# Five-layer graph convolution on one core: bias additions between the two message products, and part of the state's normalisation on ScalarE

### What is the reference?

```python
for i in range(DEPTH):                     # DEPTH = 5
    W = ssp(rbf @ fw1[i] + fb1[i]) @ fw2[i] + fb2[i]     # filters, one row of 128 per edge
    W = W * C[:, None]
    h = x @ lin1_w[i]
    msg = h[src] * W                                     # gathered rows times filters
    agg = jax.ops.segment_sum(msg, dst, num_segments=n) / denom
    x = x + ssp(agg) @ lin2_w[i] + lin2_b[i]
    mu = jnp.mean(x, axis=-1, keepdims=True)
    var = jnp.mean((x - mu) ** 2, axis=-1, keepdims=True)
    x = (x - mu) * jax.lax.rsqrt(var + 1e-05) * ln_g[i] + ln_b[i]
```

### Which lines change?

In a convolution layer's loop over the groups, VectorE's order becomes: product of half 0, bias addition of half 0 of the next group, product of half 1, slot back, bias addition of half 1. Before, both products came first, then the slot, then both additions. Between layers, the subtraction of the mean and the multiplication by the deviation (two VectorE operations over 128x3200) become 25 activations over 128x128 on ScalarE; VectorE computes `neg_mean` for them first and waits for them before its two remaining operations.

```diff
+                def scale_state():                      # ScalarE
+                    act.wait_ge(shift_full, 1)
+                    act.sem_inc(shift_full, -1)
+                    for t in range(TILES):
+                        ins = act.activation(y[:, t, :], u[:, t, :], ACT.Identity, scale=rstd[:, t:t + 1], bias=neg_mean[:, t:t + 1])
+                    ins.then_inc(scaled_full, 1)
...
                 with act.Fori(0, DEPTH - 1):
                     conv_edges(last=False)
+                    scale_state()
                 conv_edges(last=True)
...
-                def take_filters(l, g):
-                    for h in range(2):
-                        dve.wait_ge(filt_full, 1)
-                        dve.sem_inc(filt_full, -1)
-                        dve.tensor_tensor(msg_of(g, h)..., filt_ps[h]..., over_tiles(fb2[:, l, :], HALF), ALU.add).then_inc(filt_free, 1)
+                def take_filters(l, g, h):
+                    dve.wait_ge(filt_full, 1)
+                    dve.sem_inc(filt_full, -1)
+                    dve.tensor_tensor(msg_of(g, h)..., filt_ps[h]..., over_tiles(fb2[:, l, :], HALF), ALU.add).then_inc(filt_free, 1)
...
                         for g in range(GROUPS - 1):
                             rows_in(g)
                             messages(g, 0)
+                            take_filters(l, g + 1, 0)
                             messages(g, 1)
                             stage(g)
-                            take_filters(l, g + 1)
+                            take_filters(l, g + 1, 1)
                             if g + 2 < GROUPS:
                                 softplus_rest(g + 2)
...
                 with dve.Fori(0, DEPTH - 1) as l:
                     conv_edges(l, last=False)
+                    own(dve.scalar_tensor_tensor(neg_mean[:, :], mv[:, :, 0], -1.0, rstd[:, :], ALU.mult, ALU.mult))
+                    dve.sem_inc(shift_full, 1)
                     begin_conv(l + 1)
-                    own(dve.tensor_tensor(y[:, :, :], u[:, :, :], mv[:, :, 0:1].broadcast_to([P, TILES, D]), ALU.subtract))
-                    own(dve.tensor_tensor(y[:, :, :], y[:, :, :], over_nodes(rstd), ALU.mult))
+                    dve.wait_ge(scaled_full, 1)
+                    dve.sem_inc(scaled_full, -1)
                     own(dve.tensor_tensor(y[:, :, :], y[:, :, :], over_tiles(ln_g[:, l, :], TILES), ALU.mult))
                     own(dve.tensor_tensor(y[:, :, :], y[:, :, :], over_tiles(lb2[:, l + 1, :], TILES), ALU.add))
```

More of the change, by code:

```diff
@@ L240, in build @@
         agg_zero = sem("agg_zero")
+        scaled_full = sem("scaled_full")
         mean_full = sem("mean_full")
@@ L1336, in softplus_rest @@
                                                  ALU.max, ALU.add).then_inc(ssp_full, 1)
-                def take_filters(l, g):
-                    for h in range(2):
-                        dve.wait_ge(filt_full, 1)
-                        dve.sem_inc(filt_full, -1)
-                        dve.tensor_tensor(msg_of(g, h).rearrange("p (c d) -> p c d", d=D),
-                                          filt_ps[h].rearrange("p (c d) -> p c d", d=D),
-                                          over_tiles(fb2[:, l, :], HALF), ALU.add).then_inc(filt_free, 1)
+                def take_filters(l, g, h):
+                    dve.wait_ge(filt_full, 1)
+                    dve.sem_inc(filt_full, -1)
+                    dve.tensor_tensor(msg_of(g, h).rearrange("p (c d) -> p c d", d=D),
+                                      filt_ps[h].rearrange("p (c d) -> p c d", d=D),
+                                      over_tiles(fb2[:, l, :], HALF), ALU.add).then_inc(filt_free, 1)
                 def messages(g, h):
@@ L1422, in conv_edges @@
                         softplus_rest(1)
-                        take_filters(l, 0)
+                        take_filters(l, 0, 0)
+                        take_filters(l, 0, 1)
                         own(match(onehot[:, 0, :, :], 0))
```

### What does the profiler show before the change?

How to read it: one execution, slowest core, us unless ns; L and a number is a source line. 1 busy time by engine, 2 the same in 40 slices (tenths; PEclk the granted TensorE clock), 3 DMA queues, 4 the chain that set the end, 5 groups by cost and what they waited for, 6 DMA issues and landing times. The chain is left out here.

```text
span 4442.6 us, 56169 instructions
## 1 busy us (share of the span) xinstructions
PE 2495.7 (56%) x13164; PEld 2233.2 (50%) x13164; DVE 2255.9 (51%) x7419; ACT 2152.1 (48%) x5584; POOL 3251.0 (73%) x3339
## 2 busy tenths in 40 slices
PE   2554456666566665667656676567763333334334
PEld 2544456565455654656546566466663333333333
DVE  3322256666666666666666666677763333322221
ACT  2444456655566655665555665556653545510000
POOL 5777767777677776777767777677774777767776
PEclk8555567777677776777767777666665555555555
DMA  6333222222222222222222222222221222212221
GB/s 131 99 99 99 78 61 69 68 71 58 62 70 69 70 58 64 67 71 68 58 64 67 71 68 58 62 67 68 68 57 39 58 57 58 57 49 56 55 56 53
DMA packets 193643, 297.41 MB, mean 67 GB/s; under 512 B 81669, under 2 KB 116194, under 8 KB 193302
## 3 DMA queue, kind: packets, MB, share of 16 engines
q0 software_dynamic: 106496, 219.17, 19.2%
q10 hardware_dynamic: 33974, 57.75, 4.6%
q1 hardware_dynamic: 52832, 16.73, 1.6%
HBM read 272.15 MB, written 21.27 MB: 66 GB/s over the span
## 5 line engine op out<-in xcount | busy, mean ns | idle before, releaser
L598 POOL DMA_INDIRECT rows<-table,staged_src x3328 | 3244.4, 975 | 1175.8 <-issue 890.8
L770 PE MATMUL pD<-scatter,msg 128*128 128x80 f32 x4160 | 755.5, 357 | 682.1 <-PEq L768 673.9
L770 PEld LDWEIGHTS pD<-scatter,msg 128*128 128x128 f32 x4160 | 713.1, 266 | 757.7 <-issue 757.6
L691 PE MATMUL pD<-scatter,rows 128*128 128x80 f32 x2496 | 572.0, 423 | 665.2 <-PEq L683 360.5
L762 PE MATMUL pC<-fw,hidden 128*128 (+1 forms) x4160 | 819.5, 375 | 184.6 <-PEq L760 183.7
L691 PEld LDWEIGHTS pD<-scatter,rows 128*128 128x128 f32 x2496 | 544.4, 330 | 690.5 <-issue 690.5
L762 PEld LDWEIGHTS pC<-fw,hidden 128*128 128x128 f32 x4160 | 770.9, 284 | 216.0 <-issue 215.2
L908 ACT ACTIVATE scatter<-onehot,c_e 128x80 f32<-128x80 bf16 x2080 | 549.4, 346 | 669.1 <-ACTq L906 669.0
L1348 DVE TENSOR_TENSOR msg<-msg,rows 128x512 f32<-128x512 f32 x520 | 336.7, 688 | 592.9 <-DVEq L1142 588.1
L1131 DVE TENSOR_SCALAR onehot<-win,dst_rel 128x80 bf16<-128x80 f32 x2912 | 557.1, 285 | 31.4 <-DVEq L1060 31.1
L1138 DVE COPY staged_src<-src_i 128x8 int32<-128x8 int32 x416 | 76.0, 183 | 752.2 <-DVEq L1150 752.2
(11 more groups left out here) (195 smaller groups left out, 1681.3 us busy)
## 6 DMA issues: line engine op xcount, KB each, us to landing
rows<-table,staged_src POOLq DMA_INDIRECT x3328
basis<-basis_d ACTq DMA_DIRECT2D x130, 256.0 KB, 2.8
table<-node_rows SPq DMA_DIRECT2D x66, 128.0 KB
msg<-in_edge_weight_dram ACTq DMA_DIRECT2D x54, 128.0 KB, 3.5
basis_d<-basis ACTq DMA_DIRECT2D x26, 256.0 KB, 3.7
hidden<-in_edge_weight_dram ACTq DMA_DIRECT2D x48, 128.0 KB, 3.3
table<-node_rows SPq DMA_DIRECT2D x11, 132.0 KB
out_dram<-node_rows SPq DMA_DIRECT2D x11, 128.0 KB
```

The lines of the kernel that those rows point to most:

```text
L598: pool.indirect_dma_start(out=rows[:, s, j, 0:width], out_offset=None, in_=tab[:, :], in_offset=bass.IndirectOffsetOnAxis(ap=staged_src[:, ...
L691: mm = pe.matmul(sum_ps, rows[:, g % RING, j, 0:D], scatter[:, g % 2, j, :], start=(j == 0), stop=(j == CH - 1))
L770: mm = pe.matmul(sum_ps, msg_of(g, h)[:, c * D:(c + 1) * D], scatter[:, g % 2, HALF * h + c, :], start=(h == 0 and c == 0), stop=(h == 1 a ...
```

### What were the times without the change?

| | |
|---|---|
| median of 3 runs | 4443.06 us (4440.54 to 4443.99) |
| profiled execution: its own time, its span | 4444.43 us, 4442.6 us |
| PE busy | 2495.7 us (56%) |
| DVE busy | 2255.9 us (51%) |
| ACT busy | 2152.1 us (48%) |
| POOL busy | 3251.0 us (73%), of it 3244.4 us in 3328 gathers (L598), mean 975 ns |
| idle of POOL just before the gathers | 1175.8 us, 890.8 us of it "issue" |
| `scatter` on ACT (L908, 128x80) | 2080 activations of 346 ns |
| message product on DVE (L1348, 128x512) | 520 of 688 ns |
| bias addition on DVE (L1342, 128x512, from PSUM) | 520 of 681 ns |
| granted TensorE clock, mean | 0.64 of full speed |

### Did it help?

The kernel now needs 0.85% less time.

The changed kernel takes 4404.82 us (median of 4 runs, 4401.62 to 4405.75), the kernel before 4442.17 us in the same comparison: 37.4 us less, ratio 0.9915, 95% interval 0.9897 to 0.9932. The profiled execution took 4401.62 us, the fastest of the four; its span is 4399.8 us against 4442.6. The profiled execution before, 4444.43 us, was in turn slower than all four timed ones (at most 4443.99), so the two traces lie a few microseconds further apart than the medians.

What follows compares the result with a forecast made beforehand. GpSimd's gathers were taken to bound the layers. Savings of 20 us between layers and 25 us inside made 45 us, 4398 us, a little less if phases differ; predicted 4401 us, range 4388 to 4426.

Steps and rivals of the forecast that it cites:

- GpSimd sets the pace, the other engines have slack: In the layers: GpSimd's gathers bound the time, 1.244 us each; work moved on other engines counts only where it disturbs gathers.
- the ring of ten groups: At the next layer's start: it hides VectorE and ScalarE beginning a few microseconds later.
- Between the layers: four long gathers become two, 5.1 us x 4 = 20 us: At four layer changes: two y operations stay, each holding one gather, about 5.3 us instead of 10.45; some 20 us saved.
- ScalarE's part ahead of the two operations: 8.7 us: Between layers: about 25 x 0.35 = 8.7 us on ScalarE before the two remaining y operations, while gathers pass.
- Inside the layers: about 0.10 us per group, 25 us: In the group loop: the gather that fell into the second product falls into the bias addition, free; 52 x 5 groups.
- the 0.15 that the prediction had as its average: Inside the second layer: about 8 us left after deducting the layer change's 10.45, or 0.15 us per group.
- the 0.09 of one single row: Inside a layer: the loss per group in the row shown, a gather at 2041.37 stretched to 1.03 us by the second product.
- The way to the other side: the bias addition holds gathers up too: In the group loop: displaced second product catches another gather too, 0.2 us more per group, about 4475 us; slower given 0.04.
- The sum: Whole kernel: 20 us between layers and 25 us inside, together 45 us, 4398 us; a little less if phases differ.

### Why was the prediction right?

**Main cause.** The pace is set by GpSimd, which issues 3328 gathers one after the other, and a gather that starts while VectorE runs an operation on two SBUF inputs waits until that operation ends. The change takes such operations out of the gathers' way. The gathers took 3201.2 us instead of 3244.4, 43.2 us less, and the span fell from 4442.6 to 4399.8 us. In the traces of this kernel, the one before and five variants 866 of 871 gathers that started inside a product of two SBUF tensors were held, and none of 1803 that started inside the bias addition, which has one input in PSUM. Two VectorE operations of the same shape and 7.13 us, added at each layer change, cost nothing when one input was in PSUM (4408.45 us, where the kernel before took 4447.16: ratio 0.9914, that of the changed kernel is 0.9915) and 17.1 us more than that when both were in SBUF (4425.53 us). The Trainium skill, "SBUF — State Buffer", section "Who interferes with whom", states this: a VectorE instruction with two SBUF inputs contends with a GpSimd instruction that reads SBUF, one with a single SBUF input outside the two-port modes does not. The two added pairs agree with it, 3.33 us per gather against 0.94. That an indirect gather behaves as such an instruction is what these pairs show.

**GpSimd sets the pace, the other engines have slack.** Right. ScalarE got 25 activations more per layer change (9.7 us) and VectorE began the next layer 1.5 us later; with the harmless pair added it began 7 us later still, and the time stayed the same. GpSimd's idle time in front of the gathers is 1175.8 to 1176.9 us in all seven traces, so the ring of ten groups covers it. TensorE's clock does not show in the time either: the kernel with the pair in SBUF took 4425.18 and 4426.42 us at a mean granted clock of 0.70, 4425.49 and 4425.57 at 0.64.

**Between the layers: four long gathers become two, 5.1 us x 4 = 20 us.** Right by the trace: 22 long gathers with 56.5 us of excess became 14 with 37.4, 19.1 us less. With this part alone the kernel took 4431.64 us against 4445.76, 14.1 us less. The 5 us between the two numbers are not explained; in the trace of that kernel, from another chip, gathers that nothing holds are 0.002 us longer each.

**ScalarE's part ahead of the two operations: 8.7 us.** It took 9.7 us, of no consequence, for gathers pass freely beside ScalarE: seven of 0.94 us in that stretch.

**Inside the layers: about 0.10 us per group, 25 us.** Right in the net: the stretches between 0.965 and 1.9 us fell from 41.2 to 18.3 us, 22.9 less over 260 groups, 0.09 each. That the size fits is partly luck. The cost before was 0.16 us per group, close to the 0.15 that the prediction had as its average before it went on with 0.10, near the 0.09 of one single row; and not every gather became free, as it supposed: the products held 240 gathers by 35.3 us in all before and still 45 by 11.2 us after. The two errors nearly cancel. With the new order alone the kernel took 4423.51 us against 4445.76, 22.2 us less. That it is where the products stand, and no earlier release of the filters, is shown by a kernel with the bias addition ahead of both products: it took 4442.95 us against 4445.76, although the filters leave PSUM sooner, and its short stretches came to 52.0 us, 33.7 more than in the changed kernel.

**The way to the other side: the bias addition holds gathers up too.** It does not: of 1803 gathers that started inside it none took over 0.965 us. The price of a wrong place was real, though: it came with the product itself once that stood 0.6 us later in the group.

**The sum.** 45 us were expected by the mechanism, 42.8 in the profiled pair, 37.4 between the medians; the time given, 4401, already allowed for less than the full sum, and 4404.82 lies well within 4388 to 4426.

### What carries over to other kernels?

When GpSimd's indirect gathers set the pace, judge every VectorE operation by whether it reads two tensors from SBUF, not by how busy VectorE is. Long ones between stages are better moved to ScalarE or fed from PSUM; short ones can be placed so that no gather begins inside them, but that place is a matter of 0.1 us and moves with the order of the neighbours, so read the gather durations in the timeline after every reordering. A gather row much longer than the median, ending a fixed time after a VectorE operation does, is the sign to look for. Two inputs in SBUF are not the only sign: one operation with a single tensor input, in SBUF, held a gather in each of the seven traces (the third item of the list below).

### What did the runs show of the hardware?

- A held gather ends 0.82 us after the VectorE operation that held it (2229.29 against 2228.47; 2034.91 against about 2034.1; 0.81 to 0.83 us in all held gathers of the layers), and enters in the gap between two of them: two operations of 3.49 us that follow each other with 0.23 us between hold one gather each.
- A gather is held at its start only. A product that began 0.11 us after a gather did (2040.64 against 2040.53) left it at 0.95 us. In the seven traces 184 products began 0.02 to 0.12 us after a gather with VectorE otherwise idle by then: none of these gathers took over 0.95 us, and no product over 0.695. 52 products began 0.03 to 0.10 us before a gather: all of these gathers were held, by up to 0.52 us. So a gather that overlaps a product for most of its length may pay nothing, and the phase between the two engines decides. For VectorE's two-port modes the Trainium skill, "SBUF — State Buffer", section "Who interferes with whom", says that whichever of the two starts first has the shared interface for the whole instruction; a product that began within a gather was not made to wait for its end here.
- A `tensor_scalar` over 128x3280 with one tensor input, in SBUF, early in the first layer, held the gather that started inside it by 1.5 us in every trace. In the changed kernel:

```profile
586.10 1.87 DVE L1536 TENSOR_SCALAR deg<-deg 128x3280 f32<-128x3280 f32 x1
586.31 2.48 POOL L599 DMA_INDIRECT rows<-table,staged_src  x1 [0.30 <-issue]
589.09 0.94 POOL L599 DMA_INDIRECT rows<-table,staged_src  x1 [0.30 <-issue]
```

- Placing one addition of 0.68 us ahead of the first product instead of behind it cost 34.6 us of 4443 (37.4 us gained by the changed kernel, 2.8 with the addition first; ratios 0.9915 and 0.9994), over 260 groups.
